# Four graph layers on one core: a tile of every fourth batch, and 26 scatter columns, moved one row at a time by SyncE and ScalarE; layer 0's mean summed by TensorE

**Trace summary.** One profiled execution on the slowest core, in us unless ns is written; L12 is line 12 of the kernel. 1 busy time (PEld: TensorE's weight loads), 2 busy tenths in 40 slices (PEclk: granted clock), 3 DMA queues, 4 the chain that ended last, 5 costly groups with the idle time before them and its releaser, 6 DMA issues. The chain is left out here.

```text
span 7336.1 us, 94949 instructions
## 1 busy us (share of the span) xinstructions
PE 4026.5 (55%) x24517; PEld 3505.3 (48%) x24525; DVE 3627.3 (49%) x8648; ACT 1016.1 (14%) x2015; POOL 4612.3 (63%) x4812
## 2 busy tenths in 40 slices
PE   1035764656658888877777833333633333555555
PEld 0023543555547777667666532323423333554554
DVE  8999886666668777434444322222322222332323
ACT  1000001222225433311111100000100000111111
POOL 3777776777760100177777477777477776777674
PEclk6555555666669999866666766666766666777778
DMA  2000002333346200222222322222322221322221
GB/s 72 10 2 2 2 4 73 105 108 107 105 113 233 75 0 0 81 52 52 52 52 52 103 52 52 52 52 52 106 52 52 52 52 44 72 58 56 55 57 45
DMA packets 422341, 443.28 MB, mean 60 GB/s; under 512 B 314460, under 2 KB 329910, under 8 KB 422002
## 3 DMA queue, kind: packets, MB, share of 16 engines
q0 software_dynamic: 152688, 264.85, 14.4%
q1 hardware_dynamic: 260614, 124.34, 6.3%
q10 hardware_dynamic: 8928, 52.83, 1.8%
HBM read 339.63 MB, written 108.40 MB: 61 GB/s over the span
## 5 line engine op out<-in xcount | busy, mean ns | idle before, releaser
L2178 POOL DMA_INDIRECT Y_rows<-scratch_Y,rel_rows x2352 | 2256.4, 959 | 902.7 <-issue 716.2
L2332 PE MATMUL acc<-Y_rows,onehot 128*128 x5040 | 977.5, 381 | 1412.6 <-SPq L2123 1301.0
L2332 PEld LDWEIGHTS acc<-Y_rows,onehot 128*128 128x128 f32 x5040 | 943.5, 292 | 1440.4 <-issue 1440.3
L2227 DVE TENSOR_SCALAR onehot<-col,loc,edge_weight 128x128 f32<-128x128 f32 x2520 | 667.9, 368 | 1485.4 <-PE acc L2332 1485.4
L2472 POOL DMA_INDIRECT T_rows<-scratch_T,dir_rows x784 | 755.6, 964 | 305.7 <-issue 246.9
L1395 POOL DMA_INDIRECT Q_rows<-scratch_Q,rows x806 | 764.5, 949 | 267.5 <-issue 222.6
L934 POOL DMA_INDIRECT scratch_rec<-scatter_recs,scatter_rows x782 | 773.2, 989 | 250.3 <-issue 231.4
L1547 PE MATMUL psum_h<-PN,onehotT 128*128 x1612 | 521.4, 464 | 409.3 <-ACT attr_termsT L1502 214.3
L1547 PEld LDWEIGHTS psum_h<-PN,onehotT 128*128 128x128 f32 x1612 | 423.1, 321 | 473.3 <-issue 436.3
L2581 PE MATMUL acc<-w1e_wide,attrT 112*128 112x128 f32 x1568 | 301.4, 349 | 361.8 <-DVE messages L2497 332.0
L2581 PEld LDWEIGHTS acc<-w1e_wide,attrT 112*128 112x128 f32 x1568 | 266.0, 254 | 387.8 <-DVE messages L2497 343.7
(11 more groups left out here) (484 smaller groups left out, 6615.2 us busy)
## 6 DMA issues: line engine op xcount, KB each, us to landing
scratch_c<-c_gamma ACTq DMA_DIRECT2D x62, 832.0 KB
c_in<-scratch_c SPq DMA_DIRECT2D x62, 832.0 KB, 4.4
scratch_Y<-Y_window SPq DMA_DIRECT2D x75, 512.0 KB, 2.6
Y_rows<-scratch_Y,rel_rows POOLq DMA_INDIRECT x2352, 2.5
slots<-scratch_rec SPq DMA_DIRECT2D x806, 2.0 KB
Q_rows<-scratch_Q,rows POOLq DMA_INDIRECT x806
T_rows<-scratch_T,dir_rows POOLq DMA_INDIRECT x784
scratch_rec<-scatter_recs,scatter_rows POOLq DMA_INDIRECT x782
```

Source lines behind the costliest of these rows:

```text
L2178: nc.gpsimd.indirect_dma_start(rows[:, to, :], None, table, bass.IndirectOffsetOnAxis(ap=K["rel_rows"][:, t:t + 1], axis=0))\
L2227: made = nc.vector.tensor_scalar(oh[:, h, u, :], K["col"][:, 0:P], loc[:, t], K["weight"][:, t], ALU.is_equal, ALU.mult)
L2332: added = nc.tensor.matmul(ps[:, ds(win[u], P)], oh[:, h, u, :], rows_f[:, ds(at[u], F)], start=False, stop=True, skip_group_check=True)
```

**Old kernel.**

| what | before |
|---|---|
| median of 3 runs | 7340.76 us (7340.02 to 7348.5) |
| profiled execution, its span | 7337.76 us, 7336.1 us |
| scatter by source, 91.5 to 1128 us: POOL, DVE, PE busy | 787, 945, 432 of 1036.5 us |
| layer 2's round 0, 3095 to 4090 us: POOL, PE busy | 754, 734 of 995 us |
| round 1, 4160 to 5150 us: POOL, PE busy | 750, 342 of 990 us |
| round 2, 5213 to 6206 us: POOL, PE busy | 751, 338 of 993 us |
| layer 3, 6300 to 7295 us: POOL, PE busy | 716, 563 of 995 us |

**Task.**

```python
# layer 0                                  (row, col = edge_index)
ef = concatenate([x[row], x[col], edge_attr]); h = ef @ W1 + b1
mu = mean(h, axis=0); ...                  # over the edges
# layer 2, three times
msg = x[src]; seg = dst * r + etype
sums = segment_sum(msg, seg); cnt = segment_sum(1, seg)
h = (sums / maximum(cnt, 1)).reshape(n, r, -1)
out = einsum('nrf,rfo->no', h, W) + x @ root + bias
# layer 3, for each half of the edges
m = concatenate([x[src], edge_attr, req]); h = relu(m @ W1 + b1) @ W2 + b2
h_in = segment_sum(h, dst)                 # h_out for the second half
out = relu(((1 + eps) * x + h_in + h_out) @ Wu + bu)
```

**Modification.** SyncE scatters the last 13 columns of turn 2 and ScalarE the first 13 of the last turn, a DMA for each record at an address taken from a register; TensorE and ScalarE first transpose the places into rows. In every fourth batch of layer 2, the last tile is loaded by SyncE row by row (128 DMAs of 512 bytes), spread over the four batches; in rounds 1 and 2 ScalarE loads the tile before it likewise. In layer 3 SyncE does the same for the last tile of every fourth batch, into a buffer of its own, and attributes get four buffers instead of two. Layer 0's mean, until now two products and two reductions on VectorE, becomes 50 matmuls of TensorE with the degrees as stationary operand, placed right behind the counts. Some semaphores are shared that were separate.

```diff
+def scatter_rows(eng, S, K, table, places, k):
+    for c in range(OWN):                                   # OWN = 13
+        for e0 in range(0, P, ONE_LOAD):                   # ONE_LOAD = 16
+            at = some_offsets(eng, places[c:c + 1, k, :], e0, ONE_LOAD, E - 1)
+            for u in range(ONE_LOAD):
+                e = e0 + u
+                eng.dma_start(table[ds(at[u], 1), :], K["rec0_sb"][e:e + 1, OWN_AT[k] + c, :])\
+                    .then_inc(S[f"row_scattered{k}"].sem, 16)
...
-            turn(2, 0, 16 * CS)
+            turn(2, 0, 16 * CS, columns=range(CS - OWN))
...
-            turn(TURNS - 1, 0, 16 * CS * (TURNS // 2), last=True)
+            turn(TURNS - 1, 0, 16 * CS * (TURNS // 2) - 16 * OWN, last=True, columns=range(OWN, CS))
...
-            for i, (t, n) in enumerate((("QN", "deg"), ("PN", "out_deg"))):
-                step(nc.vector.tensor_tensor(big, K[t][:, 0:NW, :], over_f(K[n][:, :], NW), ALU.mult))
-                step(nc.vector.tensor_reduce(red[:, i, :], big.rearrange("p w f -> p f w"), AX.X, ALU.add))
...
+            pe.wait_ge(S["mean_parts"].sem, 1)
+            for t, n in (("QN", "deg"), ("PN", "out_deg")):
+                for w in range(NW):
+                    nc.tensor.matmul(mps, K[n][:, w:w + 1].to_broadcast([P, P]), K[t][:, w, :], start=t == "QN" and w == 0,
+                                     stop=False)
...
+        def by_rows(l, g):
+            return (2 if l else 1) if g % EVERY == EVERY - 1 else 0      # EVERY = 4
+        def load_rows(eng, t, quarter, single):
+            part = P // EVERY
+            numbers = K["row_numbers"][t % QT:t % QT + 1, t // QT, :]
+            for e0 in range(quarter * part, (quarter + 1) * part, ONE_LOAD):
+                at = some_offsets(eng, numbers, e0, ONE_LOAD, NW * P * R - 1)
+                for u in range(ONE_LOAD):
+                    eng.dma_start(rows[e0 + u:e0 + u + 1, t % SLOTS, :], table[ds(at[u], 1), :]).then_inc(single.sem, 16)
...
                 for g in range(2 * gathers):               # layer 2, SyncE
-                    turns = l * (2 * gathers // RING) + g // RING + 1
-                    sp.wait_ge(ring[g % RING].sem, 16 * BG * turns)
+                    mine = g // EVERY * EVERY + EVERY - 1
+                    if g % EVERY == 0 and runs_done(mine):
+                        sp.wait_ge(S["summed"].sem, S["summed"].n + n * l + runs_done(mine))
+                    load_rows(sp, mine * BG + BG - 1, g % EVERY, single)
+                    sp.wait_ge(ring[g % RING].sem, ring_count(l, g))
+                    if g == mine:
+                        sp.wait_ge(single.sem, 16 * P * (g // EVERY + 1))
+                        if l:
+                            sp.wait_ge(S[f"single_act{l}"].sem, 16 * P * (g // EVERY + 1))
                     sp.sem_inc(S["landed"].sem, 1)
...
+                for g in range(EVERY - 1, 2 * gathers, EVERY):           # ScalarE, rounds 1 and 2
+                    if runs_done(g):
+                        act.wait_ge(S["summed"].sem, S["summed"].n + n * l + runs_done(g))
+                    for quarter in range(EVERY):
+                        load_rows(act, g * BG + BG - 2, quarter, S[f"single_act{l}"])
+                    act.wait_ge(S[f"single_act{l}"].sem, 16 * P * (g // EVERY + 1))
...
-                        for u in range(g * BG, (g + 1) * BG):            # GpSimd
+                        for u in range(g * BG, (g + 1) * BG - by_rows(0 if isinstance(l, int) else 1, h * gathers + g)):
...
+            for b in range(2 * nt):                        # layer 3, SyncE
+                mine = b // MRING * MRING + MRING - 1
+                if b + 2 < 2 * nt:
+                    load_attr(b + 2)
+                if b % MRING == 0 and b:
+                    need(sp, S["c_made"], NG * b)
+                t, part = mine * BG + BG - 1, P // MRING
+                numbers = K["dir_numbers"][t % QT:t % QT + 1, t // QT, :]
+                for e0 in range(b % MRING * part, (b % MRING + 1) * part, ONE_LOAD):
+                    at = some_offsets(sp, numbers, e0, ONE_LOAD, 2 * NW * P - 1)
+                    for u in range(ONE_LOAD):
+                        sp.dma_start(single[e0 + u:e0 + u + 1, :], table[ds(at[u], 1), :]).then_inc(S["single3"].sem, 16)
...
-                for u in range(BG):                        # layer 3, GpSimd
+                for u in range(BG - (b % MRING == MRING - 1)):
```

More of the change, by code:

```diff
@@ L40 @@
 SLOTS = RING * BG
+EVERY = 4
+ONE_LOAD = 16
 GROUPS_T = [(0, 4), (4, 8), (8, 11), (11, 14)]
 assert HT % SLOTS == 0 and HT % (MRING * BG) == 0 and HT % 4 == 0 and HP % 4 == 0 and QP <= P
-assert HP - HT == 2 * BG and NW - 1 <= 2 * BG
+assert HP - HT == 2 * BG and NW - 1 <= 2 * BG and HT // BG % EVERY == 0
 PS_, LS = P, -(-E // P)
@@ L49 @@
 FIRST = 3 * CS
+OWN = 13
+OWN_AT = (FIRST - OWN, (TURNS - 1) * CS)
 NOWHERE = 1 << 20
@@ L94 @@
     "ranked": "the ranks of the columns after the first turns",
+    "places_turned": "places of the records that SyncE and scalar scatter, transposed, in PSUM",
+    "places_back": "and in SBUF, as whole numbers",
+    "row_scattered0": "records scattered one by one by SyncE",
+    "row_scattered1": "by scalar",
     "scatter_go": "(a place for a wait before scatters)",
@@ L147 @@
     "ring6": "in its seventh",
+    "single0": "rows that SP loads one by one, layer 2's first round",
+    "single1": "second",
+    "single2": "third",
+    "single_act1": "rows that scalar loads one by one, layer 2's second round",
+    "single_act2": "third",
+    "single3": "rows of layer 3's table that SyncE loads one by one",
+    "slots_in2": "layer 3: attributes of batches 2, 6, ..",
+    "slots_in3": "of batches 3, 7, ..",
     "landed": "batches of rows that are there, in their order, layer 2",
     "runs_in": "edges of the tiles of layer 2 and 3's runs, a run to a partition",
[L150 to L153, removed]
     "attr_made": "a batch's attributes, masked and split",
@@ L190 @@
     "right_taken": "right half by vector",
-    "y_stored0": "the window's rows of the table are in DRAM, windows 0, 4, ..",
+    "y_stored0": "rows of layer 2's or 3's table are in DRAM, windows or turns 0, 4, ..",
     "y_stored1": "windows 1, 5, ..",
@@ L216 @@
     "sums_out_v": "by vector",
[L217 to L220, removed]
     "wu_made": "a bank of h Wu, in PSUM",
@@ L893, in _ @@
                     .then_inc(S["rec_out"].sem, 16)
+            sp.wait_ge(S["places_back"].sem, 1)
+            scatter_rows(sp, S, K, d["rec0"], places_own, 0)
             sp.wait_ge(S["rec_made"].sem, 4)
@@ L931, in turn @@
                 pool.sem_inc(S["scatter_go"].sem, 1)
-                for k in range(CS):
+                for k in columns:
                     parts = REM if last and k == CS - 1 else PS_
@@ L1101, in _ @@
             tile_table(nc, step, K, tmp, K["tot0"][:, :], T0, 0, E, tab[:, 0, :, :])
+            v.wait_ge(S["counted"].sem, LD // COLS + TURNS)
+            inv = K["inv_count"]
+            step(nc.vector.tensor_copy(inv[:, :], cps[:, 0, 0:NKEY]))
+            step(nc.vector.tensor_reduce(K["deg"][:, :], inv[:, :].rearrange("p (w r) -> p w r", r=R), AX.X, ALU.add))
+            step(nc.vector.tensor_copy(K["deg_f"][:, :], cps[:, 0, NKEY:NKEY + NW]))
+            step(nc.vector.tensor_copy(K["out_deg"][:, :], cps[:, 1, 0:NW]))
+            v.wait_ge(S["attr_summed"].sem, 1)
+            nc.vector.tensor_copy(ea_b[:, :], fps[0:2, P:2 * P]).then_inc(S["mean_parts"].sem, 1)
             window, tile, spare = (tmp[3][:, k, :] for k in range(3))
@@ L1179, in _ @@
         def _(pe):
+            for k in range(2):
+                if k:
+                    pe.wait_ge(S["ranked"].sem, 1)
+                nc.tensor.transpose(cps[0:OWN, k, 0:P], K["pos0"][:, OWN_AT[k]:OWN_AT[k] + OWN], K["ident"][:, :])\
+                    .then_inc(S["places_turned"].sem, 1)
             pe.wait_ge(S["window_counts"].sem, S["window_counts"].n + 1)
@@ L1860, in _ @@
                 nc.gpsimd.tensor_scalar(dst, dst, K["half_base"][0:QP, k // 4, k % 4:k % 4 + 1], None, ALU.add)
+            pool.wait_ge(S["slots_in0"].sem, S["slots_in0"].n + 128)
+            nc.gpsimd.tensor_copy(K["row_numbers"][0:QT, :, :], K["tile_ids"][0:QT, :, :, 3])
+            for h in range(2):
+                nc.gpsimd.tensor_scalar(K["dir_numbers"][0:QT, 4 * h:4 * h + 4, :], K["tile_ids"][0:QT, 4 * h:4 * h + 4, :, 0],
+                                        2.0, float(h), ALU.mult, ALU.add)
         @block.vector
@@ L1983, in turn_ids @@
                 if i:
-                    pe.wait_ge(S["ids_back"].sem, i)
+                    need(pe, S["locs_back"], i)
                 for k in range(4):
@@ L2096, in stage_rgcn, with ring_count, runs_done @@
         late = K["late_loads"]
+        def by_rows(l, g):
+            return (2 if l else 1) if g % EVERY == EVERY - 1 else 0
+        def ring_count(l, g):
```

(91 more changed lines are left out.)

65 lines of the change are left out of this document (31 added, 34 removed).

**Estimate beforehand.** GpSimd's gathers and scatters were taken to set the pace: 88 + 18 + 20 = 126 us saved, less some 10 us, so 7340 − 116 = about 7225 us, between 7190 and 7315.

**Outcome.** New time over old: 0.9874, so faster.

The changed kernel took 7251.22 us (median of four runs; 7247.3 to 7253.63) against 7344.63 us for four runs of the kernel before; the ratio is 0.9874, with a 95% interval of 0.9859 to 0.9889. That is 93 us less.

The account below looks back on a forecast made before the run.

Parts of the forecast that it names:

- 70 gathers at 1.26 us, 88 us in layer 2: Layer 2: 14 tiles in the first round and 28 in each other round leave GpSimd's queue, saving 88 us.
- the first round would give some back: Layer 2's first round: TensorE has little slack; some 10 us off the gain, later landings at rounds' ends included.
- A single row at 0.30 to 0.36 us on SyncE, 128 of them with their loads in 47 to 55 us: SyncE's rows in a window of four batches: issue plus register move 0.3 to 0.36 us each, eight loads 9 us.
- It fits, in layer 3 with little to spare: 18 us: Layer 3: SyncE's 47 to 55 us fit GpSimd's window of 69 us, so 14 fewer gathers save 18 us.
- The scatter's stage gives 20 us, not 51, as VectorE ends it: Scatter's stage: 33 us leave GpSimd, the mean's 18 us leave VectorE; VectorE then ends it, so about 20 us.
- The way to slower, 0.55 us a row without its loads, 79 us a window, and each of 56 windows behind: Dearer single rows: a window takes 79 us against 71 us, losing about 450 us, some 7750 us; slower 0.15.

**Why the prediction was mostly right, and where it failed.**

The forecast was 7225 us, 116 us less; 93 us less were measured, 7251 us. The main cause is the forecast one: GpSimd's queue of indirect DMAs paces layer 2, and 70 tiles were taken off it. With these tiles given back to GpSimd and all else kept, the kernel took 80 us more (ratio 0.9983 against 0.9874), 72 us of it visible in the rounds' lengths. That the total came so near is partly luck: layer 3 missed its forecast by some 50 us, and 29 us came from a gain that nobody foresaw.

- *70 gathers at 1.26 us, 88 us in layer 2.* The mechanism held; the tiles were worth 72 us. In rounds 1 and 2 the worth was 33 us each, near the 35 us of 28 gathers. In round 0 it was only 6 us of 18, because TensorE could not follow: its last matmul on gathered rows ended 31 us behind the last gather (4072.0 against 4041.0 us), before 21.5 us (4109.0 against 4087.5), and its waits for landed rows in this round fell from 23.2 us to 1.4 us. That the first round would give some back was foreseen.
- *An unforeseen gain of some 29 us.* A gather in layers 2 and 3 took 944 to 947 ns at the median instead of 955 ns and started 1.25 us after the last, not 1.26 us; layer 0's hardly changed (944 and 947 ns). It was there also with all tiles of layer 2 or of layer 3 on GpSimd, when the rounds were 7.0, 6.1 and 7.2 us and layer 3's stretch 8.5 us shorter than before. Moving the index arrays in SBUF, or renumbering the semaphores, in the kernel before did not bring it (955 and 956 ns, ratios 1.000 and 0.9999). What does is open. Without it about 64 us would have been gained.
- *A single row at 0.30 to 0.36 us on SyncE, 128 of them with their loads in 47 to 55 us.* This is the step that failed. The row's own instructions were about as cheap as assumed, 0.225 us for the issue and 0.066 us of register work, but a quarter of a tile, 32 rows with two loads of 16 numbers, took 16.3 to 16.6 us from start to start, 0.51 us a row; 128 take about 66 us from the release to the last issue. The eight loads cost 1.23 us each instead of 1.1 us, 0.08 us a row; the rest, some 0.14 us a row or 18 us a tile, is time between the instructions, which the forecast put at nothing. The Trainium skill ("DMA: Bandwidth & Descriptors", the section on SWDGE vs HWDGE vs iDMA) says that SyncE's and ScalarE's descriptors come from dedicated hardware and GpSimd's from a program. The trace agrees as far as one issue goes, 0.225 us against GpSimd's 0.95 us, but for rows at scattered addresses it is one issue a row: GpSimd's 1.25 us for 128 rows is 0.01 us a row.
- *It fits, in layer 3 with little to spare: 18 us.* It did not fit. In layer 2 the loads of a tile may start three batches ahead of the batch that needs it, thanks to the ring, and some 65 us of them lie just inside the 68 us of GpSimd's 54 gathers (SyncE waited 13 times in round 1 for its single rows to land, 1.7 us at most). In layer 3 there is one buffer, so the 66 us start only when VectorE has added the window of four batches before, and its addition of 8 us follows: 75 us a window, where 56 gathers take 71 us. Layer 3 grew by 25.6 us. With its tile given back to GpSimd the kernel took 34 us less (ratio 0.9828). With two neighbouring rows moved by each DMA, half the issues (every second row is then a wrong one), VectorE's 183 us of waits for single rows vanished and the kernel took 62 us less (0.9789). So SyncE's time to issue the rows, in series with the addition, made layer 3 longer.
- *The scatter's stage gives 20 us, not 51, as VectorE ends it.* 22 us came, and VectorE does end it, but the sum behind the 20 us is not the one that the traces show. Before, GpSimd's scatter ended the stage, 7 us after VectorE had finished (1132.0 us; the next stage began at 1139.0 us). The mean's 18 us left VectorE, but it finished only 15.6 us earlier, at 1116.4 us, as it now takes over TensorE's counts for the mean earlier and waits 4.5 us for them. These 15.6 us and the wait of some 6 us that fell away behind VectorE make the 22 us. The rows took SyncE 819 us instead of 710 us, still inside the stage. The two parts work only together: the shared scatter with the mean on VectorE moved layer 0's first gather by 1 us, and the mean on TensorE with the whole scatter on GpSimd moved it by none (it came 6 us later), one run each; in the first VectorE ends the stage, at 1137.6 us, and in the second GpSimd's scatter does.
- *The way to slower, 0.55 us a row without its loads, 79 us a window, and each of 56 windows behind.* The price lay between this and the forecast: about 66 us a window, loads included. That was enough for a slowdown where the slack was smallest, in layer 3, and for none in layer 2.

In the sum, the traces give -22 us for the scatter's stage, -72 us for the tiles of layer 2, -29 us for quicker gathers and +34 us for layer 3's single rows (25.6 + 8.5), with -1 us elsewhere: -90 us, as the two spans differ (7336.1 and 7245.7 us).

**What to carry to other kernels.**

Single-row DMAs on SyncE and ScalarE can relieve a GpSimd that is bound by its indirect DMAs, but at about 0.5 us a row (loads of the numbers included) one engine replaces one gather of 128 rows in about 65 us, which paid only where the rows could be asked for long before they were needed. Price a helper by its whole cycle, from the release of its buffer to the use of its data, not by its issue time: the same 66 us were free with a ring of seven batches and cost 34 us behind a single buffer. Where two engines end a stage within a few us of each other, relieving either alone brought nothing here; look for the second one before sizing the first.

**What was not expected of the hardware.**

- The same indirect gather of 128 rows of 512 bytes took 955 ns in one program and 945 ns in another, at the median of thousands, in two layers but not in a third (944 and 947 ns in layer 0). The scatter's went the other way: with all its columns on GpSimd it took 969 ns instead of 958 ns at the median. The address of the index arrays was ruled out, and for layer 2 the semaphores' numbers; shared semaphores and the rest of the program were not tried.
- A DMA of two neighbouring rows, 1 KB, cost SyncE hardly more than one of a single row (237 ns against 228 ns, medians in layer 3).
- A load of 16 numbers from SBUF into registers took 1.23 us on SyncE and 1.32 us on ScalarE (medians in layer 2), the worth of five row issues of 0.225 us.
